# One token group's experts run beside the next group's attention

## The edit

The two blocks become one. Group 0 goes through attention alone; after that each engine's list holds the 24 chunks of group u in 72 slots (gate, up, down of each chunk), with the attention steps of group u+1 placed at fixed slots. Expert PSUM use goes from two gate and two up banks to one of each; the other four banks serve attention. The weights of a chunk are loaded once, split into high and low parts, and stored to DRAM; from there both parts are loaded in every chunk of every group. Silu becomes `(tanh(g/2) + 1) * g`, the half being taken into the router weights. The up product is scaled by the router weight on VectorE, the product with the gate and the low part of the result are on GpSimd. The context is laid out by kind, main rows first, so that the K and V projections use no zero-padded operands; V goes through DRAM into its diagonal layout. The reciprocal square roots start from an integer seed on VectorE in place of Ln and Exp on ScalarE.

```diff
-SLOTS = 3
...
+UP_RING, DN_RING, CB_RING, RAW_RING = 3, 5, 3, 3
+EARLY = 13
+BESIDE = dict(zip((0, 1, 3, 4, 6, 8, 9, 11, 12, 14, 16), range(EARLY, CHUNKS)))
+RSQRT_SEED = 0x5F3759DF
...
+    wr = [at(place, f"wr{i}", [P, RAW]) for i in range(RAW_RING)]
+    up_w = [at(place, f"up_w{i}", [P, 2, UPW], F32R) for i in range(UP_RING)]
+    dn_w = [at(place, f"dn_w{i}", [P, 2, DNW], F32R) for i in range(DN_RING)]
+    cb = [at(place, f"cb{i}", [P, GROUP]) for i in range(CB_RING)]
+    t_gate = [at(place, f"t_gate{i}", [P, GROUP]) for i in range(2)]
+    hid = [at(place, f"hid{i}", [P, GROUP]) for i in range(2)]
...
+    FF = nc.alloc_psum_tensor("FF", [P, 4, 512], F32)
+    AT = nc.alloc_psum_tensor("AT", [P, 4, 512], F32)
+    G_BANK, U_BANK, ACC = FF[:, 0, :], FF[:, 1, :], FF[:, 2:4, :]
+    X0, X1, Y0, Y1 = range(4)
...
+            def weights(i):
+                if i >= GROUPS * CHUNKS:
+                    return
+                c = i % CHUNKS
+                if i < CHUNKS:
+                    sp.wait_ge(s_ws[c % 2], 16 * (c // 2 + 1))
+                parts = w_dram[c].rearrange("p (a d) -> p a d", a=2)
+                wait("up", i - UP_RING + 1)
+                sp.dma_start(up_w[i % UP_RING][:].bitcast(F32), parts[:, :, 0:UPW]).then_inc(s_up_w[i % UP_RING], 16)
+                wait("down", i - DN_RING + 1)
+                sp.dma_start(dn_w[i % DN_RING][:].bitcast(F32), parts[:, :, UPW:]).then_inc(s_dn_w[i % DN_RING], 16)
+            def shares(u, j):
+                i = u * CHUNKS + j
+                r = i % CB_RING
+                if j == 0:
+                    sp.wait_ge(sem["c_out"], 16 * (u + 1))
+                wait("uc", i - CB_RING + 1)
+                first, cut = j * P // INTER, INTER - j * P % INTER
+                for e, a, b in ((first, 0, cut), (first + 1, cut, P)):
+                    src = c_dram[e:e + 1, u * GROUP:(u + 1) * GROUP].broadcast_to([b - a, GROUP])
+                    sp.dma_start(cb[r][a:b, :], src).then_inc(s_cb[r], 16)
...
+            def values_load(g):
+                sp.wait_ge(sem["v_st"], 16 * (g + 1))
+                wait("ctx", 4 * g)
+                sp.wait_ge(sem["zero_v"], 1)
+                rows = v_dram[g]
+                main = rows[0:PER_GROUP * MAIN].rearrange("(b i) d -> i b d", i=MAIN)
+                dca = rows[PER_GROUP * MAIN:].rearrange("(b i) d -> i b d", i=DCA)
+                for e in range(2):
...
+            for u in range(GROUPS):
+                for j in range(CHUNKS):
+                    weights(u * CHUNKS + j + LAG)
+                    shares(u, j)
+                    if u == 0 and j - 1 in BESIDE:
+                        c = BESIDE[j - 1]
+                        split_store(c)
+                        if c + RAW_RING < CHUNKS:
+                            raw_load(c + RAW_RING)
...
+            def split_low(c):
+                pool.wait_ge(sem["split_hi"], c + 1)
+                t = ws[c % 2]
+                G.tensor_tensor(t[:, 1, :], wr[c % RAW_RING][:], t[:, 0, :].bitcast(F32), ALU.subtract)\
+                    .then_inc(sem["split_lo"], 1)
...
+            def hidden(i):
+                pool.wait_ge(sem["gt"], i + 1)
+                pool.wait_ge(sem["uc"], i + 1)
+                G.tensor_tensor(hid[i % 2][:], t_gate[i % 2][:], hid[i % 2][:], ALU.mult).then_inc(sem["h"], 1)
+            def hidden_low(i):
+                pool.wait_ge(sem["hi"], i + 1)
+                G.tensor_tensor(h_lo[i % 3][:], hid[i % 2][:], h_hi[i % 3][:].bitcast(F32), ALU.subtract)\
+                    .then_inc(sem["lo"], 1)
...
+            def gate_tanh(i):
+                act.wait_ge(sem["gate"], i + 1)
+                wait("h", i - 1)
+                A.activation(t_gate[i % 2][:], G_BANK, ACT.Tanh, scale=0.5).then_inc(sem["tanh"], 1)
+            def hidden_high(i):
+                act.wait_ge(sem["h"], i + 1)
+                wait("down", i - 2)
+                A.activation(h_hi[i % 3][:], hid[i % 2][:], ACT.Copy).then_inc(sem["hi"], 1)
...
+            def gated(i):
+                dve.wait_ge(sem["tanh"], i + 1)
+                V.scalar_tensor_tensor(t_gate[i % 2][:], t_gate[i % 2][:], 1.0, G_BANK, ALU.add, ALU.mult)\
+                    .then_inc(sem["gt"], 1)
+            def shared_up(i):
+                dve.wait_ge(sem["up"], i + 1)
+                dve.wait_ge(s_cb[i % CB_RING], 32 * (i // CB_RING + 1))
+                wait("lo", i - 1)
+                V.tensor_tensor(hid[i % 2][:], U_BANK, cb[i % CB_RING][:], ALU.mult).then_inc(sem["uc"], 1)
...
+            def project_v(g, b):
+                if g == 0:
+                    pe.wait_ge(sem["wv_lo"], 1)
+                pe.wait_ge(sem["k_diag"], 2 * g + b + 1)
+                for t in (2 * b, 2 * b + 1):
+                    ins = split_product(AT[:, Y0 + b, (t % 2) * D:(t % 2 + 1) * D], context(t),
+                                        weight(W_VD if t == 3 else W_VM, D), True, True)
+                ins.then_inc(sem["v"], 1)
...
-                A.activation(hid[r][:], G8[j % 2], ACT.Silu).then_inc(ev["silu"], 1)
...
+            def up(u, j, part):
+                i = u * CHUNKS + j
+                w = up_w[i % UP_RING]
+                dst, name = ((G_BANK, "gate"), (U_BANK, "up"))[part]
+                if part == 0:
                     if j == 0:
...
+                        pe.wait_ge(sem["x2_lo"], 2 * u + 2)
+                    pe.wait_ge(s_up_w[i % UP_RING], 16 * (i // UP_RING + 1))
+                wait(("gt", "uc")[part], i)
+                for c in range(KC):
+                    f = slice((2 * c + part) * P, (2 * c + part + 1) * P)
+                    ins = split_product(dst, (w[:, 0, f], w[:, 1, f]), (x2_hi[u % 2][:, c, :], x2_lo[u % 2][:, c, :]),
+                                        c == 0, c == KC - 1)
+                ins.then_inc(sem[name], 1)
+            def down(i):
+                u, j = i // CHUNKS, i % CHUNKS
+                w = dn_w[i % DN_RING]
+                pe.wait_ge(sem["lo"], i + 1)
+                pe.wait_ge(s_dn_w[i % DN_RING], 16 * (i // DN_RING + 1))
+                if j == 0:
+                    wait("acc_sb", 2 * u)
                 for m in range(KC):
                     f = slice(m * P, (m + 1) * P)
...
+                    ins = split_product(ACC[:, m, :], (w[:, 0, f], w[:, 1, f]), (h_hi[i % 3][:], h_lo[i % 3][:]),
+                                        j == 0, j == CHUNKS - 1)
+                ins.then_inc(sem["down"], 1)
...
+            steps = {
+                0: [(project_k, 0)], 1: [(project_k, 1)], 5: [(x_transposes, 0)], 6: [(x_transposes, 1)],
+                9: [(project_q, 0)], 10: [(project_q, 1)], 17: [(k_transposes,), (q_transposes, 0)],
+                18: [(q_transposes, 1)], 20: [(project_v, 0)], 22: [(project_v, 1)], 24: [(scores, 0)], 28: [(scores, 1)],
+                38: [(p_transposes, 0)], 40: [(attend, 0)], 41: [(p_transposes, 1)], 43: [(attend, 1)],
+                44: [(p_transposes, 2)], 46: [(attend, 2), (project_o, 0)], 47: [(p_transposes, 3)], 49: [(attend, 3)],
+                52: [(project_o, 1)], 57: [(x2_transposes, 0)], 58: [(x2_transposes, 1)], 61: [(logits,)],
+                69: [(combined_transposes,)]}
+            for u in range(GROUPS):
+                for j in range(CHUNKS):
+                    i = u * CHUNKS + j
+                    for s in range(3):
+                        k = 3 * j + s
+                        if s < 2:
+                            up(u, j, s)
+                        elif i >= LAG:
+                            down(i - LAG)
+                        if k == 37 and u:
+                            finish(u - 1)
+                        for step, *arg in steps.get(k, ()) if u < LAST else ():
+                            step(u + 1, *arg)
+            for i in range(GROUPS * CHUNKS - LAG, GROUPS * CHUNKS):
+                down(i)
+            finish(LAST)
```

More of the change, by code:

```diff
@@ L76, in build @@
[L76 to L89, removed]
@@ new lines, in build @@
+    xn = at(place, "xn", [P, TILES, D])
+    kn = at(place, "kn", [P, TILES, D])
+    f_hi = at(place, "f_hi", [P, 2, KC, HALF], F32R)
+    f_lo = at(place, "f_lo", [P, 2, KC, HALF], F32R)
+    sq = [at(place, f"sq{i}", [P, 512]) for i in range(2)]
+    qT = at(place, "qT", [P, 2, KC, HALF])
+    k_diag = at(place, "k_diag", [P, KC, PER_GROUP, 2, SEQ])
+    raw_at = [place[0]]
+    prob = [at(place, f"prob{i}", [P, RT, 2 * KC * 2, SEQ]) for i in range(2)]
+    w_raw = at(raw_at, "w_raw", [P, W_END])
@@ new lines, in build @@
+    assert raw_at[0] <= place[0]
+    v_sb = at(place, "v_sb", [P, TILES, D])
+    v_diag = at(place, "v_diag", [P, PER_GROUP, 2, HC * HD])
+    v_cols = v_diag[:].rearrange("p b e (d h) -> p b (e d) h", h=HC)
+    pT = [at(place, f"pT{i}", [P, HC, P]) for i in range(2)]
+    x2_hi = [at(place, "x2_hi0", [P, KC, GROUP], F32R)]
+    x2_lo = [at(place, "x2_lo0", [P, KC, GROUP], F32R)]
+    split_at = [place[0]]
+    x2_hi.append(at(place, "x2_hi1", [P, KC, GROUP], F32R))
```

(279 more changed lines are left out.)

1396 lines of the change are left out of this document (527 added, 869 removed).

## What the kernel has to compute

```python
# attention; the last 16 of the 64 context rows of a batch are the "dca" kind, the first 48 the "main" kind
q = ln(heads(layernorm(x) @ Wq + bq))
k, v = ln(heads(y_main @ Wk + bk)), heads(y_main @ Wv + bv)
k_dca, v_dca = ln(heads(y_dca @ Wkv_dca[:, :256] + ...)), heads(y_dca @ Wkv_dca[:, 256:] + ...)
x = x + (attn(q, k, v) + attn(q, k_dca, v_dca)) @ Wo + bo
# experts
h = layernorm(x)
probs = softmax(h @ gate_weight.T)
combine = top-8 of probs, renormalised, entries under TAU dropped, renormalised
for e in range(32):
    g, u = split(h @ gate_up[e].T)
    x += ((silu(g) * u) @ down[e].T) * combine[:, e]
```

## Baseline

| | before |
|---|---|
| time, median of 3 runs | 691.0 us (690.2 to 691.87) |
| profiled execution: span | 684.3 us |
| PE busy | 574.7 us (84%) |
| DVE busy | 350.8 us (51%) |
| ACT busy | 277.1 us (40%) |
| POOL busy | 238.0 us (35%) |
| data moved by DMA | 55.98 MB, 82 GB/s on average |
| instructions | 11602 |

### Profiler output for the unedited kernel

One profiled execution on the slowest core, in us unless ns is written; L12 is line 12 of the kernel. 1 busy time (PEld: TensorE's weight loads), 2 busy tenths in 40 slices (PEclk: granted clock), 3 DMA queues, 4 the chain that ended last, 5 costly groups with the idle time before them and its releaser, 6 DMA issues.

```text
span 684.3 us, 11602 instructions
## 1 busy us (share of the span) xinstructions
PE 574.7 (84%) x3656; PEld 464.0 (68%) x3656; DVE 350.8 (51%) x771; ACT 277.1 (40%) x562; POOL 238.0 (35%) x249
## 2 busy tenths in 40 slices
PE   1476696597586688979889799999999999999996
PEld 0365485386384466858667688888888888888885
DVE  4835857866856746566675433333433333433333
ACT  2344463463564334454343333333333333333332
POOL 2101311311311303434434444444444444444442
PEclk9879699599797589999999999999999999999999
DMA  7900001000101022422222343333343332333330
GB/s 259 396 4 1 1 1 62 0 0 5 59 1 63 1 74 81 144 83 83 70 95 75 93 127 94 95 97 97 87 129 97 92 92 92 106 109 92 93 91 31
DMA packets 37105, 55.98 MB, mean 82 GB/s; under 512 B 5200, under 2 KB 21712, under 8 KB 36304
## 3 DMA queue, kind: packets, MB, share of 16 engines
q1 hardware_dynamic: 33984, 50.62, 24.0%
q10 hardware_dynamic: 3088, 4.95, 2.0%
HBM read 48.99 MB, written 2.36 MB: 75 GB/s over the span
## 4 chain that ended last, share of the span: by engine, by line
PE 58%; issue 18%; DVE 12%; ACT 5%; POOL 4%; DMA 2%; DVEq 0%; POOLq 0%; SPq 0%; ACTq 0%
PE S L1177 5%; PE F L1165 5%; PE F L1164 5%; PE S L1178 5%; PE F L1163 5%; PE S L1179 5%; PE M L1163 5%; PE M L1165 5%; PE M L1164 5%; POOL dn_lo L1035 2%; PE F L233 2%; PE F L234 2%; PE F L235 2%; PE F L260 2%; DVE mx L774 1%
## 5 line engine op out<-in xcount | busy, mean ns | idle before, releaser
L1031 POOL TENSOR_TENSOR hid<-hid,cb 128x512 f32<-128x512 f32 x96 | 124.2, 1294 | 246.3 <-ACT hid L1067 246.3
L1071 ACT ACTIVATE h_hi<-hid 128x512 fp32r<-128x512 f32 x96 | 60.7, 633 | 227.4 <-DVE hid L1122 122.5
L1122 DVE TENSOR_TENSOR hid<-M,hid 128x512 f32<-128x512 f32 x96 | 66.3, 690 | 160.6 <-POOL hid L1031 156.4
L1126 DVE TENSOR_TENSOR h_lo<-hid,h_hi 128x512 fp32r<-128x512 f32 x96 | 66.4, 692 | 79.7 <-ACT h_hi L1071 73.6
L529 POOL TENSOR_TENSOR prob<-prob,sm 128x768 f32<-128x768 f32 (+1 forms) x32 | 32.8, 1046 | 170.1 <-DVE sm L792 170.1
L1177 PE MATMUL S<-h_hi,dn_hi 128*128 128x512 f32 x192 | 76.3, 397 | 3.7 <-DVE acc_sb L1135 3.5
L1163 PE MATMUL M<-x_hi,up_hi 128*128 (+1 forms) x192 | 76.3, 398 | 3.4 <-DVE hid L1122 3.4
L1163 PE MATMUL F<-x_hi,up_hi 128*128 (+1 forms) x192 | 76.8, 400 | 1.5 <-ACT hid L1067 1.5
L1165 PE MATMUL F<-x_hi,up_lo 128*128 (+1 forms) x192 | 76.4, 398 | 0.0
L1164 PE MATMUL F<-x_lo,up_hi 128*128 (+1 forms) x192 | 76.4, 398 | 0.0
L1165 PE MATMUL M<-x_hi,up_lo 128*128 (+1 forms) x192 | 75.9, 395 | 0.0
(11 more groups left out here) (171 smaller groups left out, 1019.9 us busy)
## 6 DMA issues: line engine op xcount, KB each, us to landing
cb<-c_dram SPq DMA_DIRECT2D x64, 192.0 KB, 2.9
dn_raw<-w_down SPq DMA_DIRECT2D x96, 128.0 KB, 2.7
cb<-c_dram SPq DMA_DIRECT2D x64, 128.0 KB, 3.0
up_raw<-w_up SPq DMA_DIRECT2D x4, 1536.0 KB, 11.9
cb<-c_dram SPq DMA_DIRECT2D x64, 64.0 KB, 2.5
x<-x SPq DMA_DIRECT2D x4, 512.0 KB, 4.0
out<-y_out ACTq DMA_DIRECT2D x4, 512.0 KB, 4.5
x_hi<-f_hi SPq DMA_DIRECT2D x3, 512.0 KB, 3.2
```

The lines of the kernel that those rows point to most:

```text
L1031: G.tensor_tensor(hid[r][:], hid[r][:], cb[r][:], ALU.mult).then_inc(ev["scaled"], 1)
L1071: A.activation(h_hi[j % 2][:], hid[r][:], ACT.Copy).then_inc(ev["h_hi"], 1)
L1122: V.tensor_tensor(hid[r][:], U8[j % 2], hid[r][:], ALU.mult).then_inc(ev["h"], 1)
L1126: V.tensor_tensor(h_lo[j % 2][:], hid[r][:], h_hi[j % 2][:].bitcast(F32), ALU.subtract)\
```

## Measured

The edit cost 1.7% of the run time.

The changed kernel takes 701.9 us (median of 4 runs, 700.7 to 702.8) against 690.6 us before (688.7 to 691.9): a ratio of 1.017, 95% interval 1.0148 to 1.0192. It is slower by 1.7%, where a gain of 7% was forecast, and lies 9 us above the range. One run further down, of 684.0 us against 669.0 to 678.4 of its own kernel, was in a slow state, and medians and ratios leave it out.

A forecast was written before the change was run, and what follows sets the result against it. The prediction took TensorE to bound the experts, with attention of three groups added: group 0 alone 110 us, experts 397, attention 81, tail 8, stalls 40, together 636, plus about 7 outside the span, 643 us, range 603 to 693.

The forecast's parts named there:

- Experts bound by TensorE at 4.14 us a chunk: Expert phase: TensorE has no gap, two matmuls of one gate kind per chunk, 96 chunks cost 397 us.
- Attention of three groups adds 81 us of TensorE work: Attention placed under expert matmuls: an estimated 27 us of TensorE work a group at full clock, added to the experts.
- The K and V projections: In attention: 85.6 us of overlapping records over four groups before, predicted to shrink to about a third.
- 110 us for group 0 alone: Start of the kernel: group 0's attention, not pipelined, with router, weight splitting and broadcast, takes 110 us.
- 40 us of stalls: Term of the span's sum for stalls, said to come from in-order queues and single banks: 40 us.
- the tail: Term of the span's sum after experts and attention: 8 us.
- In-order queues and single banks: Named source of the 40 us of stalls in the span.
- gate banks that come free late in attention's dense part: An attention group needs VectorE for about 50 us; in its dense part gate banks come free late.
- About 7 us outside the span: Time added to the 636 us span to reach the forecast of 643 us.
- The way to the slower side, each chunk's transfers in one queue, for about 720 us: Per chunk 0.79 MB weights and 0.26 MB broadcast queued, 3.7 us at 283 GB/s; at 6.2 us a chunk, about 720 us.
- A chance of 0.83 for faster: Whole kernel: chance 0.83 of faster, 0.02 of within 0.2%, 0.15 of slower.

The follow-up runs named there:

- One run further down: A run of the changed kernel with only chunks 0 and 1 loaded raw, split and stored, 2 splits instead of 24; that kernel's median is 673.6 us.

## Afterwards

### Why the prediction was wrong

The main cause of the measured outcome: putting attention beside the experts works, but the change adds two costs that are together larger than its gain. The broadcast of each chunk's router weights is requested too late, which costs 33 us: with only that request moved ahead of the weight loads, and nothing else that is computed or moved changed, the kernel took 669.2 us instead of 701.9, 3% under the kernel before. And splitting and storing the expert weights ahead of and beside the first expert group costs 28 us: with 22 of the 24 splits, their raw loads and their stores left out it took 673.6 us. With both it took 641.1 us, 7% under the kernel before, though that kernel does not do the whole computation. Which part of the second cost is the splits' work on ScalarE and GpSimd and which the traffic of loads and stores was not separated.

Point by point:

- **Experts bound by TensorE at 4.14 us a chunk.** Right of the kernel before, and still so where nothing delays it: 4.17 us a chunk in the last group, once the broadcast came in time. In the changed kernel the same chunks took 4.66 us.
- **Attention of three groups adds 81 us of TensorE work.** Too small. TensorE's records for attention cover 31.7, 33.2 and 33.6 us in the three groups, 98.5 in all, and still 93 with both added costs taken away. The K and V projections did shrink to a third, from 24 to 8 matmuls of a kind for a group.
- **110 us for group 0 alone.** The first expert step came at 116.6 us, so the term, which had the splits in it, was near. Their price there is 16 us: without them the step came at 100.4 us.
- **40 us of stalls.** This is the term that failed. From the first expert step to the end the sum had 526 us: 397 for experts, 81 for attention, 8 for the tail and 40 for stalls. Measured were 156, 154, 154 and 121 us for the four groups, 584 in all. Less the experts, the tail and attention's 98.5 us as measured, 81 us are stalls, twice the term. With both added costs taken away the stretch took 539 us, and by the same reckoning (93 us of attention) 41 us of stalls are left. So the 40 us, for which the sum gave no working, fit everything except two costs: the late request, and the splits and stores beside the first group. The sum had a term for neither. In-order queues and single banks, named as the cause, were the right kind: the queue was the sync engine's, and the single up bank closed the loop. But gate banks that come free late in attention's dense part did not show: with the broadcast in time TensorE waited 4.4 us for the up bank in the whole kernel and had no wait for the gate bank.
- **About 7 us outside the span.** Measured were 2.0 (a run of 702.8 us with a span of 700.8). The 7 is the median of 691.0 us before less the span of 684.3 of one profiled execution, which must have been a quicker run than the median.
- **The way to the slower side, each chunk's transfers in one queue, for about 720 us.** The right place for the wrong reason; that 720 is nearer to the 701.9 than the forecast is luck. It was priced by bytes over the rate of the queue. With an eighth of the weight bytes from the second group on and the order unchanged, the time fell by only 12.5 us and 65 us of broadcast waits stayed. What counts is when the request is issued: it stood in the list behind a weight load that waited for a product of TensorE. In the kernel before, the broadcast stood ahead of the load of the down weights, and the product that used it waited only for its other operand. The new order and its wait could be read in the diff.
- **A chance of 0.83 for faster** rested on a margin of 48 us, with no term for the order of requests. The two costs together took 61 us.

With both costs gone a group takes 143 us, against 140 in the sum; the difference is attention's matmuls, 31 us a group against 27. Of the stalls that are left, the largest was not tried on its own but can be seen in the changed kernel's trace: at each end of a group TensorE stands for the router's result on VectorE. The wait of the transposes there, and the windows around it:

```profile
PE AT L1061 <- DVE combined L791: 5.3, 1, 5.3
```

```profile
559.00:566.00 7.00, 7.00 (x30) 5.68 (x30) 4.95 (x22) 2.35 (x4) 2.62 (x3) 0.93 0.70 196
566.00:573.00 7.00, 2.31 (x11) 1.57 (x9) 6.50 (x20) 1.23 (x2) 3.75 (x3) 1.00 0.59 179
573.00:580.00 7.00, 6.34 (x24) 5.07 (x25) 1.82 (x5) 0.62 (x2) 1.32 (x2) 0.76 0.19 52
```

TensorE is busy 2.31 of 7 us, and the granted clock is 0.76 on average in the next 7 us, that is, about half of them at 1.2 GHz. So such a wait is paid twice.

### What to carry to other kernels

A queue that issues transfers is an in-order engine too: for each request, ask what the request ahead of it waits for, and put the small one that is needed first ahead of the large ones that prefetch. A ring of three buffers is no lookahead if the list reaches the request only when the chunk that uses it has begun. Work done once to save work in every round (here splitting the weights) has to be placed where no chain waits for its buffers, and its stores and loads belong in the sum. A wait on one engine can be paid on another and later: part of this one came back as steps of VectorE that were late and as a lower granted clock of TensorE.

### What the runs showed that was not expected

Small VectorE instructions were held up by GpSimd. The same instructions of the changed kernel, in group 0 alone (0 to 116 us) and beside the experts (116 to 566 us), with x2 to x6 against x6 to x18 records:

```profile
L552 DVE TENSOR_TENSOR nw<-rl 128x4 f32<-128x4 f32 x6 | 1.0, 162 | 0.2
L553 DVE SCALAR_TENSOR_TENSOR nw<-nw 128x128 f32<-128x128 f32 x3 | 0.9, 293 | 0.1
L695 DVE TENSOR_REDUCE sm<-prob 128x32 f32<-128x1536 f32 x2 | 3.5, 1748 | 0.8 <-ACT prob L413 0.8
```

```profile
L695 DVE TENSOR_REDUCE sm<-prob 128x32 f32<-128x1536 f32 x6 | 10.5, 1743 | 0.0
L553 DVE SCALAR_TENSOR_TENSOR nw<-nw 128x128 f32<-128x128 f32 x9 | 8.9, 985 | 0.3
L552 DVE TENSOR_TENSOR nw<-rl 128x4 f32<-128x4 f32 x18 | 8.5, 470 | 0.6
```

The two with two SBUF inputs go from 162 to 470 ns and from 293 to 985 ns on average, the reduction with one stays at 1.75 us. In one instance GpSimd's product ran from 455.81 to 457.10 us, and the VectorE instruction that began at 455.90 ended at 457.25; a reduction that began at 345.64, beside a GpSimd product from 345.87 to 347.16, took 1.74 us. These are the rows that rose most: it depends on where an instruction falls. The first line's other shape, 128x128, has two SBUF inputs too and went only from 293 to 305 ns. The Trainium skill has this on its page "SBUF — State Buffer", section "Who interferes with whom": a VectorE instruction with two SBUF inputs contends with a GpSimd instruction that reads SBUF, and a reduction never does. The trace agrees on both. The change makes GpSimd busier in the experts (two products of 1.29 us for each chunk) and puts just these small instructions beside it; what that costs in the end was not measured alone.
